# Attention's first maxima moved into the projection's block, and its turned results into the scores' banks

## The chip, the cores and the metric

The kernel runs on one core of a Trainium2 chip. The metric is device time in microseconds: the median of several runs, 970.52 us for the kernel before.

## The reference

A macaron layer on x of 2 x 1024 tokens with 256 features: half a mixture of experts, attention, half a mixture of experts again, each behind a layer norm.

```python
x = x + 0.5 * _L0_ffn_ref(_layernorm(x), Wg, w1, w2)     # 8 experts, top 2, capacity 1.25
x = x + _L0_attn_ref(_layernorm(x), Wq, Wk, Wv, Wo)
x = x + 0.5 * _L0_ffn_ref(_layernorm(x), Wg, w1, w2)
```

Attention has 16 heads of 16 features over 4 key heads. With q and k turned by position (rope):

```python
scores = einsum('bhqd,bhkd->bhqk', q, k) * scale
scores = scores + slopes[:, None, None] * minimum(pos_k - pos_q, 0)
scores = where(pos_k > pos_q, -inf, scores)
weights = softmax(scores)
out = einsum('bhqk,bhkd->bhqd', weights, v) @ Wo
```

The change touches attention alone.

## The kernel before

The program is a row of blocks: `ffn` "a", `project`, `attend`, `project_out`, `ffn` "b". In a block each engine has its own list of instructions, written out in Python, with semaphores between the lists. A block ends when all engines have come to the end of their lists; only then does the next block begin on any of them.

`project` (lines 710 to 1037) normalises X in four chunks of 512 tokens, multiplies by Wq, Wk and Wv (line 910 for q and k, line 922 for v), applies rope on VectorE and GpSimd (lines 1025, 869, 876) and stores q and k in DRAM, each as a rounded part and its rest (lines 838, 842). `load_group` (line 1040) brings them back, for one group at a time, into `qt` and `kt`, with eight DMAs on the SyncE queue. A group is one key head of one batch row, with its 4 query heads; there are 8. Group 0 is loaded after the second chunk's stores, group 1 after the third's, group 2 after the fourth's.

`attend` needs each query's largest score before it takes exponentials, so that they don't overflow. It computes the scores twice:

- *Maxima.* `max_unit` multiplies queries by keys into one of four PSUM banks, `ring`, with a second pair of matmuls that hides the future on the diagonal (`hide_future`, line 1218). `reduce_unit` on VectorE takes the row maximum (lines 1374 and 1370). A group has 40 such units, in 12 rounds. At a group's end `finish_shifts` joins them (lines 1380 to 1386), `turn_shifts` transposes the result on TensorE, `copy_shifts` takes it out of the bank (line 1394), and SyncE writes it by DMA into rows of `qt` (line 1181), so that the next score matmul subtracts it by itself.
- *Rounds.* For group n, round r, `exp_unit` computes scores with keys on the partitions into one of three banks, `score` (lines 1245, 1249), ScalarE takes the exponential into `probs` (lines 1345, 1348), and `v_round` multiplies by v (line 1265) into the one bank `oT`. A full round has four scores; they take the three banks in turn, so the fourth waits for the first one's exponential. Between two scores stand maxima units of group n + 1 (of n + 2 from round 7 on).
- *Results.* A group's sums are complete in two halves. ScalarE copies a half to SBUF (`copy_sums`, line 1337), TensorE turns it with four transposes (`turn_out`, line 1283) in round 2 or round 6, and VectorE divides (`write_out`, lines 1402 and 1405) and writes it to `attended`. Here the transposes use a bank of `ring`, which VectorE's multiply gives back.

Before the rounds can start there is a prelude: all 40 maxima of group 0, its shifts, and 16 units of group 1 (rounds 7 to 11). In the kernel before it is the first thing in `attend`, ahead of the loop over groups:

```python
            pe.wait_ge(loaded[0], 16 * GROUP_LOADS)
            for r in MAX_ORDER:
                maxima(0, r)
            turn_shifts(0)
            pe.wait_ge(loaded[1], 16 * GROUP_LOADS)
            for r in range(AHEAD, NR):
                maxima(1, r)
```

`ring_uses` writes out the order in which units, shifts and results take the ring's banks; both engines read the table.

Of the kernel before, what the change touches and what calls it, by code (L numbers as in the profile page):

```python
# [1 line left out]

# [14 lines left out]
P = 128  # L17
# [693 lines left out]
def project(nc, X, x_dram, Wq, Wk, Wv, consts, held, q_dram, k_dram, qt, kt, v_all, loaded, norm):  # L711
# [8 lines left out]
    with ExitStack() as ctx:  # L720
# [87 lines left out]
        def _(sp):  # L808
# [25 lines left out]
            for c in range(CHUNKS):  # L834
# [91 lines left out]

        @block.scalar
# [55 lines left out]
        def _(dve):  # L983
# [11 lines left out]
            dve.memset(blank[:, :], 1.0).then_inc(s_blank, 1)  # L995
            normalise_group(0)
# [31 lines left out]
            for c in range(CHUNKS + 1):  # L1028
# [6 lines left out]
                if c + 2 < CHUNKS:  # L1035
                    normalise_group(c + 2)

# [48 lines left out]
def ring_uses():  # L1086
# [12 lines left out]
    for n in range(GROUPS):  # L1099
        for r in range(NR):  # L1100
            maxima(maxima_of(n, r), r)
            if r == TURN_HIGH and n:
# [3 lines left out]
            if r == TURN_SHIFTS and n + 1 < GROUPS:  # L1106
                uses.append(("shifts", n + 1))
# [5 lines left out]
TURNS = {u: k for k, u in enumerate(u for u in USE if u[0] != "max")}  # L1113


def attend(nc, X, x_dram, held, q_dram, k_dram, qt, kt, v_all, attended, Wo, wraw, loaded):

    RING, SCORES, NPROBS = 4, 3, 4
    with ExitStack() as ctx:
# [9 lines left out]
        identf, masks = held  # L1129
# [3 lines left out]
        piecemax = sb("a_piecemax", [P, PARITY, 2, QT_TILES, 2], F32)  # L1133
        shift = sb("a_shift", [P, PARITY, 2 * QT_TILES], F32)

        shiftp = sb("a_shiftp", [P, 2, PARITY, SHIFT_ROWS, 2 * QT_TILES], F32R)
        shiftT = sb("a_shiftT", [PARITY * SHIFT_ROWS * 2 * QT_TILES, P], F32R)
        osb = sb("a_osb", [P, 2, BANK], F32)
        rsum = sb("a_rsum", [P, 2, BANK // P, GROUP], F32)

        ring = [ps(f"a_ring{i}", [P, BANK]) for i in range(RING)]
        score = [ps(f"a_score{i}", [P, BANK]) for i in range(SCORES)]
        oT = ps("a_oT", [P, BANK])

        x_in = sem("a_x_in")

        filled = [sem(f"a_filled{i}") for i in range(PARITY)]
# [475 lines left out]
```

## Time and profile before

| | us |
|---|---|
| median of 3 runs (965.06 to 971.95) | 970.52 |
| the profiled execution | 968.03 |
| its span, first to last instruction | 965.9 |
| busy: TensorE (PE) | 840.0 (87%) |
| busy: VectorE (DVE) | 550.4 (57%) |
| busy: ScalarE (ACT) | 468.9 (49%) |
| busy: GpSimd (POOL) | 238.0 (25%) |

Times in rows are microseconds from the span's start unless marked ns. A row of the timeline gives start, duration, engine, line and operation, output and inputs, how many instructions it joins, and in brackets how long the engine was idle ahead of it and what ended that. A busy PE is not PE at its peak, as the ends of its matmuls are modelled. SPq is the queue of DMAs that SyncE issues.

### The profile page before, as it was taken

To read this page: it belongs to the slowest core of one execution; us is meant where nothing else is said; L and a number is where in the kernel's file an instruction comes from. 1 tells how busy PE (TensorE), PEld (TensorE's weight loads), DVE (VectorE), ACT (ScalarE), POOL (GpSimd) and SP (SyncE) were. 2 spreads that over 40 slices of the span, in tenths; PEclk is the share of its full clock that TensorE was granted. 3 is DMA by queue.
4 is the path that set the end of the run, shared out by engine and by line. 5 is a ranking of instruction groups with operands and counts; after the bars stand their busy time and mean duration, and the time that the engine had idled before them with its cause. 6 is when DMAs were issued, how large, how long until landed. Compare 5 with 4: busy or idle time off the path is not lost. (4 is left out here: it accounts for less than half of the span.)

```text
span 965.9 us, 18087 instructions
## 1 busy us (share of the span) xinstructions
PE 840.0 (87%) x6604; PEld 707.2 (73%) x6604; DVE 550.4 (57%) x1297; ACT 468.9 (49%) x1041; POOL 238.0 (25%) x194
## 2 busy tenths in 40 slices
PE   6379999999992891899999999887469999999993
PEld 6279999999992671555555554367359999999993
DVE  6754465444541571988889887037754554444640
ACT  6134455444542431057767777746224554444540
POOL 0135334454321173000000000000043334543322
PEclk9999999999997695579999999986569999999997
DMA  9315444464415549122223000005524443654414
GB/s 321 119 50 136 126 116 89 100 141 126 74 18 120 131 139 253 38 42 52 52 52 100 3 3 2 2 1 163 186 55 127 119 90 90 140 132 123 80 19 114
DMA packets 61177, 92.76 MB, mean 96 GB/s; under 512 B 8376, under 2 KB 49976, under 8 KB 60152
## 3 DMA queue, kind: packets, MB, share of 16 engines
q1 hardware_dynamic: 45768, 71.12, 24.6%
q0 software_dynamic: 15360, 20.98, 13.2%
q8 instruction: 31, 0.51, 0.2%
q14 instruction: 18, 0.15, 0.1%
HBM read 68.62 MB, written 27.53 MB: 100 GB/s over the span
## 5 line engine op out<-in xcount | busy, mean ns | idle before, releaser
L1348 ACT ACTIVATE a_probs<-a_score 128x512 f32<-128x512 f32 (+1 forms) x256 | 126.1, 580 | 60.0 <-PE a_score L1218 45.5
L1374 DVE TENSOR_REDUCE a_piecemax<-a_ring 128x1 f32<-128x512 f32 (+1 forms) x256 | 149.0, 649 | 4.7 <-PE a_ring L1230 2.5
L1230 PE MATMUL a_ring<-kt,qt 50*128 50x512 f32 (+3 forms) x384 | 127.8, 449 | 20.9 <-PEq L720 18.9
L663 DVE SCALAR_TENSOR_TENSOR hlo_b<-up_b,hhi_b 128x320 fp32r<-128x320 f32 x128 | 62.9, 491 | 75.4 <-ACT hhi_b L507 72.4
L663 DVE SCALAR_TENSOR_TENSOR hlo_a<-up_a,hhi_a 128x320 fp32r<-128x320 f32 x128 | 62.9, 492 | 75.3 <-ACT hhi_a L507 72.3
L1249 PE MATMUL a_score<-qt,kt 52*128 52x512 f32 (+1 forms) x256 | 100.9, 466 | 4.8 <-ACT a_probs L1348 3.7
L319 POOL DMA_INDIRECT accumulated<-ysb_b,row_out_b x40 | 62.8, 1569 | 129.4 <-ACT ysb_b L515 105.4
L319 POOL DMA_INDIRECT accumulated<-ysb_a,row_out_a x40 | 62.6, 1566 | 129.4 <-ACT ysb_a L515 105.4
L1230 PEld LDWEIGHTS a_ring<-kt,qt 50*128 50x128 f32 x384 | 70.6, 209 | 30.2 <-issue 19.2
L430 PE MATMUL down_a<-w2hi_a,hhi_a 128*128 128x256 f32 x320 | 92.3, 288 | 0.0
L430 PE MATMUL down_b<-w2hi_b,hhi_b 128*128 128x256 f32 x320 | 92.3, 288 | 0.0
L430 PE MATMUL down_b<-w2hi_b,hlo_b 128*128 128x256 f32 x320 | 90.5, 283 | 0.0
L430 PE MATMUL down_b<-w2lo_b,hhi_b 128*128 128x256 f32 x320 | 90.5, 283 | 0.0
L430 PE MATMUL down_a<-w2lo_a,hhi_a 128*128 128x256 f32 x320 | 90.5, 283 | 0.0
L430 PE MATMUL down_a<-w2hi_a,hlo_a 128*128 128x256 f32 x320 | 90.5, 283 | 0.0
L411 PE MATMUL up_b<-xthi_b,w1hi_b 128*128 128x320 f32 x256 | 80.3, 314 | 0.9 <-DVE xtlo_b L655 0.9
L411 PE MATMUL up_a<-xthi_a,w1hi_a 128*128 128x320 f32 x256 | 80.2, 313 | 0.9 <-DVE xtlo_a L655 0.9
L411 PE MATMUL up_b<-xtlo_b,w1hi_b 128*128 128x320 f32 x256 | 80.0, 312 | 0.0
L411 PE MATMUL up_b<-xthi_b,w1lo_b 128*128 128x320 f32 x256 | 80.0, 312 | 0.0
L411 PE MATMUL up_a<-xtlo_a,w1hi_a 128*128 128x320 f32 x256 | 79.9, 312 | 0.0
L411 PE MATMUL up_a<-xthi_a,w1lo_a 128*128 128x320 f32 x256 | 79.9, 312 | 0.0
L1249 PEld LDWEIGHTS a_score<-qt,kt 52*128 52x128 f32 x256 | 45.0, 188 | 47.4 <-ACT a_probs L1348 35.6
(273 smaller groups left out, 2084.9 us busy)
## 6 DMA issues: line engine op xcount, KB each, us to landing
w1raw_a<-in_L_ffn_w SPq DMA_DIRECT2D x8, 1024.0 KB, 6.5
w2raw_a<-in_L_ffn_w SPq DMA_DIRECT2D x8, 1024.0 KB, 5.7
w1raw_b<-in_L_ffn_w SPq DMA_DIRECT2D x8, 1024.0 KB, 6.3
w2raw_b<-in_L_ffn_w SPq DMA_DIRECT2D x8, 1024.0 KB, 5.5
qt<-q_parts SPq DMA_DIRECT2D x16, 256.0 KB, 5.1
X<-in_L_attn_x SPq DMA_DIRECT2D x4, 512.0 KB, 5.6
normalised<-xn_a SPq DMA_DIRECT2D x4, 512.0 KB, 12.1
X<-accumulated SPq DMA_DIRECT2D x4, 512.0 KB, 5.9
```

The costliest lines, as they stand in the source:

```text
L319: pool.indirect_dma_start(out=acc[:, :], out_offset=bass.IndirectOffsetOnAxis(ap=row_out[:, e * ROWTILES + r:e * ROWTILES + r + 1], axis=0 ...
L411: mm = pe.matmul(o, w[:, k, f * P:(f + 1) * P], x[:, a:a + HALFCAP], start=(n == 0), stop=(n == 3 * KD - 1))
L430: mm = pe.matmul(o, h[:, f, r * P:(r + 1) * P], w[:, f, :], start=(n == 0), stop=(n == 3 * KF - 1))
L663: dve.scalar_tensor_tensor(hlo[:, f, a:a + HALFCAP], up[i % 4][:, 0:HALFCAP], 0.0, hhi[:, f, a:a + HALFCAP].bitcast(F32), ALU.max, ALU.sub ...
L1230: mm = pe.matmul(bank[:, at * w:(at + 1) * w], qt[lane:lane + MROWS, 2 * m + q, i * P:(i + 1) * P], kt[lane:lane + MROWS, m, k0:k0 + w], s ...
L1249: mm = pe.matmul(bank[:, 0:w], keys, qt[lane:lane + KROWS, 2 * n + p, q0:q0 + w], start=True, stop=True, skip_group_check=True)
L1348: act.activation(to[:, p, par, :], score[k % SCORES][:, 0:w], ACT.Exp).then_inc(expd, 1)
L1374: dve.tensor_reduce(piecemax[:, par, p, i:i + 1, k0 // BANK], ring[use % RING][:, 0:w], AX.X, ALU.max, negate=True).then_inc(emptied, 1)
```

## The change

The PSUM banks and what the maxima need are made once, outside the blocks (`banks`, and a `Maxima` object `mx` that holds the functions named above, their tiles and their semaphores). Then:

1. The prelude stands at the end of `project`'s lists: TensorE's and VectorE's parts behind the last chunk, the shift DMAs of group 0 behind the last loads on SyncE, where the load of group 3 also moves. `project`'s own tiles use the same banks.
2. The turned results go to a bank of the scores' three instead of the ring. ScalarE copies them to a new SBUF tile `orow` in the same round, behind its exponentials; VectorE takes the reciprocals from there one round later; GpSimd multiplies and writes `attended`, between its copies of v.

```diff
-        turn = [ps(f"p_turn{i}", [P, BANK]) for i in range(KD)]
-        halves = [[ps(f"p_half{i}{h}", [P, BANK]) for h in range(2)] for i in range(2)]
-        vps = ps("p_v", [P, BANK])
+        turn, vps = mx.ring[1:1 + KD], mx.ring[1 + KD]
+        halves = [banks[0:2], banks[2:4]]
...
+            load_group(sp, q_dram, k_dram, qt, kt, KV_HEADS - 1, loaded)
             for i in range(2):
                 for n in range(2):
                     sp.wait_ge(s_store[i][n], 16 * PARTS * CHUNKS // 2)
-            sp.wait_ge(s_load, 16)
+            mx.place_shifts(sp, 0)
+            sp.wait_ge(mx.shift_in, 16 * PARITY)
...
+            pe.wait_ge(loaded[0], 16 * GROUP_LOADS)
+            pe.wait_ge(s_load, 16)
+            pe.wait_ge(s_vout, CHUNKS)
+            for r in MAX_ORDER:
+                mx.fill_round(pe, 0, r)
+            mx.turn_shifts(pe, 0)
+            pe.wait_ge(loaded[1], 16 * GROUP_LOADS)
+            for r in range(AHEAD, NR):
+                mx.fill_round(pe, 1, r)
...
+            for r in MAX_ORDER:
+                mx.reduce_round(dve, 0, r)
+            mx.finish_shifts(dve, 0, USE["max", 0, AHEAD - 1, EACH[AHEAD - 1] - 1, 0])
+            mx.copy_shifts(dve, 0)
+            for r in range(AHEAD, NR):
+                mx.reduce_round(dve, 1, r)
...
+def score_uses():
+
+    uses = []
+    for n in range(GROUPS):
+        for r in range(NR):
+            uses.extend(("exp", n, r, x, par) for x in range(EACH[r]) for par in range(PARITY))
             if r == TURN_HIGH and n:
                 uses.append(("out", n - 1, 1))
             if r == TURN_LOW:
                 uses.append(("out", n, 0))
-            if r == TURN_SHIFTS and n + 1 < GROUPS:
-                uses.append(("shifts", n + 1))
     uses.append(("out", GROUPS - 1, 1))
     return {u: k for k, u in enumerate(uses)}
...
+            def write_out(n, c):
+                pool.wait_ge(s_rsum, 2 * n + c + 1)
+                H = BANK // P
+                m = orow[:, c, :].rearrange("p (i h d) -> p i h d", i=H, h=GROUP)
+                d = attended[:, c * H:(c + 1) * H, n * GROUP * HD:(n + 1) * GROUP * HD]
+                pool.tensor_tensor(d.rearrange("p i (h d) -> p i h d", h=GROUP), m[:, :, :, 0:HD],
+                                   rsum[:, c, :, :].rearrange("p i (h o) -> p i h o", o=1)
+                                   .to_broadcast([P, H, GROUP, HD]), ALU.mult).then_inc(attended_ok, 1)
...
             def turn_out(n, c):
-                use = USE["out", n, c]
-                pe.wait_ge(emptied, use - RING + 1)
+                k = SCORE_USE["out", n, c]
+                pe.wait_ge(expd, k - SCORES + 1)
                 pe.wait_ge(osb_ok, 2 * n + c + 1)
...
+            def copy_out(n, c):
+                act.wait_ge(out_turned, 2 * n + c + 1)
                 if n:
-                    act.wait_ge(turned, TURNS["out", n - 1, c] + 1)
-                act.copy(osb[:, c, :], oT[:, :]).then_inc(osb_ok, 1)
+                    act.wait_ge(attended_ok, 2 * (n - 1) + c + 1)
+                act.copy(orow[:, c, :], score[SCORE_USE["out", n, c] % SCORES][:, :]).then_inc(expd, 1)
...
+                    if r == TURN_HIGH and n:
+                        copy_out(n - 1, 1)
+                    if r == TURN_LOW:
+                        copy_out(n, 0)
...
+            def invert_sums(n, c):
+                dve.wait_ge(expd, SCORE_USE["out", n, c] + 1)
+                dve.reciprocal(rsum[:, c, :, :], orow[:, c, :].rearrange("p (i h d) -> p i h d", h=GROUP, d=2 * HD)[
+                    :, :, :, HD]).then_inc(s_rsum, 1)
```

How the instructions stand. VectorE at the projection's end, before (`p_terms` are rope's products; the two branches are the block's end; `a_ring` holds maxima scores):

```order
L1025 TENSOR_TENSOR p_terms<-p_half,p_tables 128x512 x4
L1025 TENSOR_TENSOR p_terms<-p_half,p_tables 64x512 x2
L720 UNCONDITIONAL_BRANCH
L1363 UNCONDITIONAL_BRANCH
L1415 MEMSET a_piecemax 128x64
L1416 MEMSET a_shiftp 128x128
L1374 TENSOR_REDUCE a_piecemax<-a_ring 128x1 x12
L1370 TENSOR_REDUCE a_piecemax<-a_ring 128x2 x4
```

And after, first the same place (`bank` is one of the four banks that are now made outside):

```order
L1042 TENSOR_TENSOR p_terms<-bank,p_tables 128x512 x4
L1042 TENSOR_TENSOR p_terms<-bank,p_tables 64x512 x2
L1226 TENSOR_REDUCE a_piecemax<-a_ring 128x1 x12
L1222 TENSOR_REDUCE a_piecemax<-a_ring 128x2 x4
L1226 TENSOR_REDUCE a_piecemax<-a_ring 128x1 x8
L1222 TENSOR_REDUCE a_piecemax<-a_ring 128x2 x4
```

then the end of the prelude, where the two branches of the block's end now stand:

```order
L1246 CAST a_shiftT<-a_ring 64x128
L1226 TENSOR_REDUCE a_piecemax<-a_ring 128x1 x12
L1222 TENSOR_REDUCE a_piecemax<-a_ring 128x2 x4
L721 UNCONDITIONAL_BRANCH
L1463 UNCONDITIONAL_BRANCH
L1226 TENSOR_REDUCE a_piecemax<-a_ring 128x1 x8
```

The block's end has moved from ahead of the 56 reductions of the prelude to behind them.

ScalarE in rounds 6 and 7 of group 0, before (`a_probs` takes the exponentials, one score bank after the other):

```order
L1348 ACTIVATE a_probs2<-a_score2 128x512
L1348 ACTIVATE a_probs2<-a_score0 128x512
L1348 ACTIVATE a_probs2<-a_score1 128x512
L1348 ACTIVATE a_probs2<-a_score2 128x512
L1348 ACTIVATE a_probs3<-a_score0 128x512
L1348 ACTIVATE a_probs3<-a_score1 128x512
L1348 ACTIVATE a_probs3<-a_score2 128x512
L1348 ACTIVATE a_probs3<-a_score0 128x512
```

And after (the scores' banks are now `bank0` to `bank2`):

```order
L1443 ACTIVATE a_probs2<-bank2 128x512
L1443 ACTIVATE a_probs2<-bank0 128x512
L1443 ACTIVATE a_probs2<-bank1 128x512
L1443 ACTIVATE a_probs2<-bank2 128x512
L1432 COPY a_orow<-bank0 128x512
L1443 ACTIVATE a_probs3<-bank1 128x512
L1443 ACTIVATE a_probs3<-bank2 128x512
L1443 ACTIVATE a_probs3<-bank0 128x512
L1443 ACTIVATE a_probs3<-bank1 128x512
```

A copy out of `bank0` stands behind round 6, and the third score of round 7 is the next to take that bank.

VectorE in rounds 4 to 8 of one group, before:

```order
L1374 TENSOR_REDUCE a_piecemax<-a_ring 128x1 x12
L1380 TENSOR_REDUCE a_shift<-a_piecemax 128x32
L1384 CAST a_shiftp<-a_shift 128x2x16
L1386 TENSOR_TENSOR a_shiftp<-a_shift,a_shiftp 128x2x16
L1402 RECIPROCAL a_rsum<-a_ring 128x16
L1405 TENSOR_TENSOR attended<-a_ring,a_rsum 128x4x64
L1374 TENSOR_REDUCE a_piecemax<-a_ring 128x1 x8
```

And after:

```order
L1226 TENSOR_REDUCE a_piecemax<-a_ring 128x1 x12
L1232 TENSOR_REDUCE a_shift<-a_piecemax 128x32
L1236 CAST a_shiftp<-a_shift 128x2x16
L1238 TENSOR_TENSOR a_shiftp<-a_shift,a_shiftp 128x2x16
L1226 TENSOR_REDUCE a_piecemax<-a_ring 128x1 x4
L1467 RECIPROCAL a_rsum<-a_orow 128x16
L1226 TENSOR_REDUCE a_piecemax<-a_ring 128x1 x4
L1246 CAST a_shiftT<-a_ring 64x128
L1226 TENSOR_REDUCE a_piecemax<-a_ring 128x1 x4
```

The multiply is gone, and the reciprocal stands one round later and reads SBUF.

## Rows read from the trace of the kernel before

**Rows 1.** the page's 40 slices: TensorE's granted clock in tenths

```profile
PEclk9999999999997695579999999986569999999997
```

**Rows 2.** timeline of VectorE and TensorE at the projection's end

```profile
358.33 3.67 DVE L1025 TENSOR_TENSOR p_terms<-p_half,p_tables 128x512 f32<-128x512 f32 x6 [3.30 <-POOL p_rot L869]
...
381.56 1.22 PE L1230 MATMUL a_ring<-kt,qt 50*128 50x512 f32 x4 [18.92 <-PEq L720]
```

**Rows 3.** timeline of the SyncE queue, and issues to landing (last column) of those two

```profile
362.42 0.58 SPq L1052 DMA_DIRECT2D qt<-q_parts  x1
qt<-q_parts SPq DMA_DIRECT2D x1, 128.0 KB, 5.1
...
373.72 0.95 SPq L842 DMA_DIRECT2D k_parts<-p_rot  x1
k_parts<-p_rot SPq DMA_DIRECT2D x1, 128.0 KB, 7.3
```

**Rows 4.** stretches: from:to, length, busy us per engine, PEclk, DMA share, GB/s

```profile
384.00:402.00 18.00, 18.00 (x91) 12.07 (x89) 18.00 (x35) 0.00 (x0) 0.00 (x0) 0.50 0.31 66
...
381.56:413.77 32.21, 29.08 (x140) 18.89 (x141) 30.40 (x60) 1.25 (x1) 1.14 (x4) 0.50 0.38 83
413.77:422.40 8.63, 8.63 (x69) 4.96 (x68) 6.11 (x12) 4.49 (x9) 0.00 (x0) 0.50 0.19 33
422.40:607.00 184.60, 181.44 (x1890) 95.23 (x1888) 157.31 (x310) 135.31 (x283) 1.76 (x6) 1.00 0.14 35
```

**Rows 5.** timeline of ACT, VectorE and TensorE, where the rounds begin

```profile
381.53 1.28 ACT L1348 ACT_TABLE_LOAD   x1 [14.17 <-PEq L720]
...
413.02 1.94 DVE L1370 TENSOR_REDUCE a_piecemax<-a_ring 128x2 f32<-128x512 f32 x4
...
413.84 0.77 PE L1249 MATMUL a_score<-qt,kt 52*128 52x512 f32 x1
```

**Rows 6.** timeline at the end of attention

```profile
635.67 0.63 PE L1283 MATMUL a_ring<-a_identf,a_osb 128*128 128x128 f32 x4 [0.80 <-ACT a_osb L1337]
636.33 0.26 DVE L1402 RECIPROCAL a_rsum<-a_ring 128x16 f32<-128x16 f32 x1 [12.78 <-PE a_ring L1283]
636.62 0.42 DVE L1405 TENSOR_TENSOR attended<-a_ring,a_rsum 128x256 f32<-128x256 f32 x1
...
637.60 0.66 PE L1476 MATMUL o_turn<-a_identf,attended 128*128 128x128 f32 x2 [1.31 <-PEq L1119]
```

**Rows 7.** rounds 6 and 7 of group 0; two waits and a copy from 425 to 595

```profile
429.33 0.50 PE L1249 MATMUL a_score<-qt,kt 52*128 52x512 f32 x1
...
430.57 0.50 PE L1249 MATMUL a_score<-qt,kt 52*128 52x512 f32 x1
431.00 0.65 PE L1283 MATMUL a_ring<-a_identf,a_osb 128*128 128x128 f32 x4
...
432.58 0.49 PE L1249 MATMUL a_score<-qt,kt 52*128 52x512 f32 x1
...
433.76 0.50 PE L1230 MATMUL a_ring<-kt,qt 50*128 50x512 f32 x1 [0.20 <-DVE attended L1405]
433.83 0.50 PE L1249 MATMUL a_score<-qt,kt 52*128 52x512 f32 x1
429.93 2.06 ACT L1348 ACTIVATE a_probs<-a_score 128x512 f32<-128x512 f32 x4 [0.60 <-PE a_score L1249]
PEld a_score L1249 <- ACT a_probs L1348: 23.0, 39, 0.8
L1337 ACT COPY a_osb<-a_oT 128x512 f32<-128x512 f32 x13 | 7.6, 586 | 0.0
```

**Rows 8.** VectorE's small instruction alone and beside GpSimd's, in the projection

```profile
310.91 0.17 DVE L52 TENSOR_SCALAR p_nwt<-p_veps 128x4 f32<-128x4 f32 x1
...
343.87 3.79 POOL L869 TENSOR_TENSOR p_rot<-p_terms 128x512 f32<-128x512 f32 x3
...
346.48 1.22 DVE L52 TENSOR_SCALAR p_nwt<-p_veps 128x4 f32<-128x4 f32 x1
```

More of the change, by code:

```diff
@@ L1 @@
 from contextlib import ExitStack
+from dataclasses import dataclass
 import numpy as np
@@ L708, with project @@
 LANES = (0, 64)
-def project(nc, X, x_dram, Wq, Wk, Wv, consts, held, q_dram, k_dram, qt, kt, v_all, loaded, norm):
+def project(nc, X, x_dram, Wq, Wk, Wv, consts, held, q_dram, k_dram, qt, kt, v_all, loaded, norm, mx, banks):
     assert CT == LNT
@@ L1101, in ring_uses @@
             maxima(maxima_of(n, r), r)
+            if r == TURN_SHIFTS and n + 1 < GROUPS:
+                uses.append(("shifts", n + 1))
+    return {u: k for k, u in enumerate(uses)}
+def score_uses():
[3 more added lines that the diff above has]
+            uses.extend(("exp", n, r, x, par) for x in range(EACH[r]) for par in range(PARITY))
             if r == TURN_HIGH and n:
@@ L1119, in attend @@
+def attend(nc, X, x_dram, held, q_dram, k_dram, qt, kt, v_all, attended, Wo, wraw, loaded, mx, banks):
+    SCORES, NPROBS = 3, 4
     with ExitStack() as ctx:
@@ L1127, in sem @@
             return ctx.enter_context(nc.semaphore(name))
-        identf, masks = held
+        identf = held[0]
         vg = sb("a_vg", [P, 2, QT_TILES, 2 * HD], F32)
         probs = [sb(f"a_probs{i}", [P, GROUP, BANK], F32) for i in range(NPROBS)]
[L1133 to L1137, printed above, removed]
         osb = sb("a_osb", [P, 2, BANK], F32)
         rsum = sb("a_rsum", [P, 2, BANK // P, GROUP], F32)
-        ring = [ps(f"a_ring{i}", [P, BANK]) for i in range(RING)]
-        score = [ps(f"a_score{i}", [P, BANK]) for i in range(SCORES)]
-        oT = ps("a_oT", [P, BANK])
+        orow = sb("a_orow", [P, 2, BANK], F32)
+        ring, score, oT = mx.ring, banks[0:SCORES], banks[SCORES]
+        RING = len(ring)
         x_in = sem("a_x_in")
-        filled = [sem(f"a_filled{i}") for i in range(PARITY)]
-        turned = sem("a_turned")
-        emptied = sem("a_emptied")
+        emptied, shift_in = mx.emptied, mx.shift_in
         scored = [sem(f"a_scored{i}") for i in range(PARITY)]
         expd = sem("a_expd")
-        s_blank = sem("a_blank")
-        s_fin = sem("a_fin")
-        shifts_ok = sem("a_shifts_ok")
-        shift_in = sem("a_shift_in")
         pv = sem("a_pv")
@@ L1160, in attend @@
         s_rsum = sem("a_rsum")
-        def max_count(m, r, x):
-            at = MAX_ORDER.index(r)
-            return UNITS * m + sum(EACH[q] for q in MAX_ORDER[:at]) + x + 1
+        out_turned = sem("a_out_turned")
+        orow_ok = sem("a_orow_ok")
+        attended_ok = sem("a_attended_ok")
         def exp_count(n, r, x):
@@ L1176, in _ @@
         def _(sp):
[L1177 to L1185 removed]
             for n in range(GROUPS):
[L1187 removed]
+                if n:
+                    mx.place_shifts(sp, n)
                 if n + KV_HEADS < GROUPS:
@@ L1251, in exp_unit @@
                 if q0 == j * P:
[L1252 removed]
+                    mx.hide_future(pe, bank, 0, w, 1, p, lane, scored[par])
                 else:
@@ L1421, in _ @@
-            copy_shifts(0)
-            for r in range(AHEAD, NR):
-                maxima(1, r)
+            def invert_sums(n, c):
+                dve.wait_ge(expd, SCORE_USE["out", n, c] + 1)
+                dve.reciprocal(rsum[:, c, :, :], orow[:, c, :].rearrange("p (i h d) -> p i h d", h=GROUP, d=2 * HD)[
+                    :, :, :, HD]).then_inc(s_rsum, 1)
             for n in range(GROUPS):
@@ L1456, in project_out @@
         alo = sb("o_alo", [P, 2, KD, P], F32R)
-        turn = [ps(f"o_turn{i}", [P, BANK]) for i in range(2)]
-        acc = [ps(f"o_acc{i}", [P, BANK]) for i in range(2)]
+        turn, acc = banks[0:2], banks[2:4]
         s_whi = sem("o_whi")
```

267 lines of the change are left out of this document (141 added, 126 removed).

## The prediction

> **What bounds the kernel now.** I read the 40 slices of the page first, and in them the row of TensorE's (PE's) granted clock: it falls to half in the middle of the span, in the 16th and 17th slice of 24.1 us each, between the projection and attention [rows 1]. A clock at half there means a PE that had stopped. Next I read the timeline around it [rows 2]. VectorE (DVE) ends its last product of the projection at 358.33 + 3.67 = 362.00, and the first maxima matmul starts at 381.56 after 18.92 us of idle, so PE stopped at 362.64. Nothing is computed on these two engines for 19 us.
>
> The hole has two reasons, and the rows of the DMA queue part them [rows 3]. The eighth load of group 0, which the first maxima need, is issued at 362.42 and lands 5.1 us later, at 367.5. From there on their data is in place. But they stand in the next block, and the projection's block ends only when its last store has landed: issued at 373.72, 7.3 us to landing, so 381.0. The next block's first instruction follows 0.5 us later. From 367.5 to 381.5 the maxima wait for a block's end and for nothing else.
>
> Then I read the stretches [rows 4]. From 381.56 to 413.77 DVE is busy 30.40 of 32.21 us: the first maxima (56 units, one reduction each) go at DVE's pace, at a granted clock of 0.50 (1.2 GHz). The first 8.63 us of the rounds of attention still run at 0.50, with PE busy throughout; from 422.40 to 607 the clock is full and PE is busy 181.44 of 184.60, DVE 157.31, ACT (ScalarE) 135.31. So in the body of attention PE is the bound.
>
> **The change, part by part.** The sum is made against the profiled execution's own 968.03 us (a span of 965.9 and 2.1 around it). The median of the three runs is 970.52, 2.5 above; I carry the difference over to that median.
>
> *Part 1, the first maxima move.* The 56 units keep their instructions; only what stands ahead of them changes. PE now waits for group 0's load, the masks and the copy of v (all long there or early), so its first matmul goes at about 367.6 instead of 381.56: 13.95 us earlier. DVE is free since 362.00. PE has then been idle for 5 us instead of 19; the clock was already at 0.50 in the idle, and I keep it there, so the stretch keeps its length: 381.56 to the end of the last reduction, 413.02 + 1.94 = 414.96, is 33.4 us [rows 5]. It ends at 401.0. Group 1's load, needed at the 41st unit (about 391), stands in the queue ahead of the store that landed at 381.0. The two memsets fall into DVE's wait for X at the projection's start. On the SyncE queue, group 3's load and the two shift DMAs now stand ahead of the block's end; the shift rows are copied at about 392 and have 9 us to land before DVE is done.
>
> *What the move costs.* Before, PE began attention's rounds at 413.8 while DVE still reduced the last units until 414.96. Now a block's end lies between: DVE's end, then a seam. The seam after attention shows its price, 636.62 + 0.42 = 637.04 to 637.60, 0.56 us [rows 6]. So the rounds start at 401.0 + 0.55 = 401.6 instead of 413.8: a gain of 12.2 us of the 13.95. The Exp table load, 1.28 us at the head of ACT's block [rows 5], was hidden under the maxima and now stands at the start of the rounds. PE's first score takes 0.77 us there, so the first exponential is at most 0.5 us late, and PE has two more scores of that length, with maxima between them, to issue before it wants that bank again: nothing.
>
> *Part 2, the turned results in the scores' banks.* Per group and half, PE's four transposes stay (0.65 us); ACT gains a copy of 128x512 from PSUM, which I price by its twin, the copy of the sums, at 0.586 us; DVE loses a reciprocal and a multiply (0.26 + 0.42 and a gap: 0.71); GpSimd (POOL) gains the multiply. That is 16 x 0.59 = 9.4 us for ACT, 16 x 0.71 = 11.4 off DVE (less 16 short reciprocals). What is on the path? Round 6 of group 0 [rows 7]: the fourth score matmul starts at 430.57, when ACT has emptied the first score's bank; the transposes follow at 431.00 and the value matmuls behind them, and round 7 begins at 432.58. ACT's four exponentials end at 429.93 + 2.06 = 431.99; the transposes end at 431.65. So the copy runs from 432.0 to 432.6, in the 0.6 us for which ACT idles before every round, and the next exponential can't come before 433.1. Round 7's third score, the one that needs the copied bank, comes behind the first (432.58 + 0.49 = 433.07) and two maxima: the copy is hidden with some 0.5 us to spare. In round 2 the scores are fewer and the room is larger. Cost taken: 0; bounds: 0 and the whole of transposes and copy in PE's path, 0.65 + 0.58 = 1.23 us for each of 15 places.
>
> What is DVE's relief worth? PE waits for the multiply once per group, 0.20 us in round 7, but that round's fourth score starts 433.83 - 432.58 = 1.25 us after its first, against 430.57 - 429.33 = 1.24 in round 6 without that wait: it is ACT's exponential that sets it. Relief taken: 0; at most 14 x 0.71 = 9.9.
>
> *GpSimd beside DVE.* A DVE instruction of 128x4 elements that took 0.17 us alone took 1.22 while GpSimd was at work [rows 8]. The Trainium skill states this as a rule (SBUF — State Buffer, "Who interferes with whom"): VectorE and GpSimd share a pair of SBUF ports under an exclusive lock, which a small SBUF-to-SBUF instruction in a fast mode, or one with two SBUF inputs, has to wait for, while a reduction does not. The rows agree, and it speaks against new GpSimd work; by the rule alone up to 14 x 0.64 = 9 us of DVE would be held, about what it is relieved of, so it takes from the relief and adds nothing to the sum. By the order, GpSimd's multiply runs beside reductions from PSUM in rounds 4 and 8; the three small instructions on the shifts stand after round 6.
>
> *Part 3, the tail of attention.* After the last transposes (end 636.30) DVE ended at 637.04. Now ACT copies (0.58), DVE inverts (0.26 at most), GpSimd multiplies 256 elements: by three of its instructions of 512 elements in 3.79 us, 1.26 each [rows 8], that is 0.63. With three hand-overs of 0.05 the end comes at 636.30 + 1.62 = 637.92: 0.9 us later. Bounds 0.5 and 1.6 (the multiply at the whole 1.26).
>
> Sum: -12.2 + 0 + 0.9 = -11.3. Own time 968.0 to 956.7; on the median, 970.5 to 959.2.
>
> **The rivals.**
>
> *R1, the clock comes back sooner.* With 5 us of idle instead of 19, PE could be at full clock when the rounds begin; the 8.63 us at half clock would shrink by up to half, 4.3 us: 955. Against it: from 384 to 402 PE shows as busy 18.00 of 18.00 us and the clock stays at 0.50 [rows 4]; it rose only 8.6 us into the rounds. The Trainium skill (TensorE: Matmul & The Clock Gate, "What's actually happening") says that the default is throttled and that activity releases the throttle; by that alone the clock would be up early in the maxima and the rounds would start at full clock. The trace does not agree for these maxima.
>
> *R2, DVE's relief is worth something.* If DVE's lag after round 6 did hold PE, up to 9.9 us more come back: 949. Against it stands the equal length of rounds 6 and 7.
>
> *R3, the seam costs more.* The rounds start after a pause of PE, and if the clock then stays at half for 4 to 8 us longer, or the maxima's stretch grows beside the projection's last work and stores, 2 to 5 us are lost: a gain of 6 to 9, 963.
>
> *R4, slower.* A turned result holds one of three score banks until ACT has copied it. If ACT is late there, PE's next round waits with transposes and copy in its path: 15 x 1.23 = 18.5 us, and 970.5 - 11.3 + 18.5 = 978. It decides from 0.75 us a place (11.3 / 15). For it: PE already waits 23.0 us for ACT's exponentials on its score loads, the longest such row of attention [rows 7]. Against it: ACT's idle of 0.60 us ahead of each round is as long as the copy.
>
> *R5, nothing moves.* If something else than the block's end held the first maxima (the load landing later beside the stores), the gain is the part of 13.95 that is left; the load's landing at 367.5 in a row speaks against it. It goes into R3.
>
> **How the numbers follow.** Forecast 0.61, R1 0.10, R2 0.06, R3 with R5 0.19, R4 0.04. A measurement of this kernel tells about 1% (9.7 us) from no change; the forecast's 11.3 is only just beyond. Own range of the forecast: part 1 within 1.5, the tail -0.4 to +0.7, the runs' spread of 7 us around it: 955 to 963. R1 and R2 take the low end to 951, R3 the high end to 966; R4 is left out. Faster by over 1%: 0.50 of the forecast's 0.61, with R1 and R2 0.66. Within 1%: 0.30. Slower: 0.04, all of it R4.
>
> **What would show it.** The profile after should show the first maxima matmul 5 us after the last matmul of the projection, at about 367.6; the last reduction ahead of the block's end at about 401; the first score 0.6 us behind it; 16 copies of about 0.59 us on ACT and 16 multiplies of 0.6 to 1.3 us on GpSimd; rounds 6 and 7 as long as before; a seam after attention 0.9 us longer. I am wrong if the maxima start later than 370, if the clock is at full in their stretch, if the third score of round 7 waits for the copy, or if a group of the body takes over 0.3 us more or less than before.

## The result, and the profile after

The changed kernel takes 956.0 us, the median of 4 runs (954.0 to 957.6), beside 968.7 for the kernel before in the same comparison; the ratio is 0.987, with a 95% interval of 0.982 to 0.991. Measured a second time, on another occasion, it took 956.1 us at a ratio of 0.985 (0.981 to 0.988). The forecast was 959.2 with a range of 951 to 966, most of the chance on faster by over 1%. The profiled execution took 955.3 us with a span of 953.1, where the one before had 968.0 and 965.9: 12.8 us less.

The slices of the page, which answer to [rows 1]. TensorE's (PE's) granted clock still drops to half in the middle, in the 16th and 17th slice, now of 23.8 us each:

```profile
PEclk9999999999998686599999999986579999999997
```

The timeline from the projection's last product to the first exponentials (start, length, engine, line, operation; in brackets the idle time ahead of it and what ended it). It answers to [rows 2] and [rows 5]:

```profile
363.79 0.28 PE L925 MATMUL a_ring<-p_whi,p_xtlo 128*128 128x64 f32 x1
...
366.78 1.22 PE L1197 MATMUL a_ring<-kt,qt 50*128 50x512 f32 x4 [2.71 <-DMA qt<-q_parts]
...
367.61 1.88 DVE L1226 TENSOR_REDUCE a_piecemax<-a_ring 128x1 f32<-128x512 f32 x3 [4.82 <-PE a_ring L1197]
...
398.17 1.94 DVE L1222 TENSOR_REDUCE a_piecemax<-a_ring 128x2 f32<-128x512 f32 x4
400.40 1.28 ACT L1443 ACT_TABLE_LOAD   x1 [34.30 <-PEq L721]
400.43 0.76 PE L1360 MATMUL bank<-qt,kt 52*128 52x512 f32 x1 [1.20 <-PEq L721]
...
401.69 1.08 ACT L1443 ACTIVATE a_probs<-bank 128x512 f32<-128x512 f32 x2
```

Four numbers matter here. The idle of 18.92 us ahead of the first maxima [rows 2] has become 2.71, and what ends it is a load of queries, no longer a block's end. The first maxima start at 366.78 instead of 381.56, 14.78 us earlier. From there to the end of the last reduction, 398.17 + 1.94 = 400.11, are 33.33 us (before 33.40). And the first score follows 0.32 us after that end, where before it had stood 1.12 us ahead of it [rows 5].

The same stretches as in [rows 4] (from:to, length, busy us of PE, its weight loads, VectorE, ScalarE and GpSimd, granted clock, DMA share, GB/s):

```profile
366.78:400.43 33.65, 29.38 (x141) 18.93 (x142) 31.34 (x60) 0.03 (x1) 2.50 (x3) 0.50 0.71 171
400.43:409.47 9.04, 9.04 (x70) 5.26 (x70) 5.49 (x9) 6.06 (x10) 0.91 (x3) 0.50 0.62 131
409.47:594.50 185.03, 183.26 (x1887) 95.92 (x1883) 152.09 (x297) 141.15 (x294) 9.70 (x20) 1.00 0.15 35
```

The maxima still run at a clock of 0.50 (1.2 GHz), and so do the first 9.04 us of attention's rounds (8.63 before). In the body PE stays the bound, 183.26 of 185.03 us; VectorE (DVE) has less, ScalarE (ACT) and GpSimd (POOL) have more.

The new work, as groups of instructions from 412 to 583 us (count, busy us, mean ns of one, idle ahead):

```profile
L1426 ACT COPY a_osb<-bank 128x512 f32<-128x512 f32 x13 | 7.6, 587 | 0.0
L1329 POOL TENSOR_TENSOR attended<-a_orow,a_rsum 128x256 f32<-128x256 f32 x12 | 7.4, 621 | 167.8 <-DVE a_rsum L1467 167.8
L1432 ACT COPY a_orow<-bank 128x512 f32<-128x512 f32 x12 | 7.2, 602 | 0.0
L1467 DVE RECIPROCAL a_rsum<-a_orow 128x16 f32<-128x16 f32 x12 | 2.9, 243 | 0.0
```

The copy of a turned result takes 602 ns, and its twin, the copy of the sums, 587 (586 was the price taken). POOL's multiply takes 621 ns (priced at 0.63 us in the tail).

The waits of PE's weight loads in the same stretch (what waits, for what: us in all, times, longest), and, in the second fence, a line of the same view of the kernel before:

```profile
PEld bank L1360 <- ACT a_probs L1443: 25.8, 46, 0.8
...
PEld bank L1356 <- ACT a_probs L1440: 3.8, 6, 0.6
PEld bank L1356 <- ACT a_orow L1432: 3.7, 6, 0.6
...
PEld bank L1386 <- ACT a_probs L1443: 1.8, 6, 0.3
```

```profile
PEld a_score L1245 <- ACT a_probs L1345: 7.5, 12, 0.6
```

This list misleads. By its names, a wait for the new copy has appeared, 3.7 us in 6 places, beside 6 waits for an exponential, where the kernel before had 12 waits for an exponential: 3.8 + 3.7 = 7.5. But the 6 are the first scores of round 3, and what holds them is not the copy. Rows of the timeline in group 2, after and then before:

```profile
464.61 0.85 PE L1376 MATMUL bank<-a_probs,a_vg 128*32 128x384 f32 x8
464.71 0.58 ACT L1432 COPY a_orow<-bank 128x512 f32<-128x512 f32 x1
465.39 0.18 PEld L1356 LDWEIGHTS bank<-qt,kt 52*128 52x128 f32 x1 [0.62 <-ACT a_orow L1432]
...
466.07 0.47 PE L1360 MATMUL bank<-qt,kt 52*128 52x512 f32 x1
```

```profile
476.77 1.09 ACT L1345 ACTIVATE a_probs<-a_score 128x512 f32<-128x512 f32 x2 [1.06 <-PE a_score L1218]
...
477.66 0.85 PE L1265 MATMUL a_oT<-a_probs,a_vg 128*32 128x384 f32 x8
...
478.44 0.18 PEld L1245 LDWEIGHTS a_score<-qt,kt 52*128 52x128 f32 x1 [0.62 <-ACT a_probs L1345]
```

In both kernels the score's weights come 0.78 us behind the start of the value products (`a_vg`) and after the same idle of 0.62 us. The exponential that is named before had ended 0.58 us earlier (477.86); the copy that is named after happens to end 0.1 us earlier. By the order in which the banks are taken, this score needs the bank that round 2's first exponential gave back. The copied bank is next taken by the first score of round 4, at 466.07, which is 0.77 us behind the copy's end. Behind round 6 it is the third score of round 7, 0.75 us behind the copy's end in groups 0 to 5 and 0.51 in groups 6 and 7. Only in round 4 of group 7 does the score follow the copy at once, after 0.05 us. So 14 of the 15 places in the rounds have room left. The last line of the list shows the turning, which now waits for a bank of the scores, 0.3 us each time.

The rounds themselves, by the starts of their first scores. Round 7 of group 1 lasts 2.67 us in both kernels (449.66 - 446.99, before 462.71 - 460.04); round 6, which ends with the turning, 3.31 against 3.25. So it is in every group: round 6 grows by 0.05 to 0.07 us and every other round keeps its length within 0.02. The exceptions are rounds 1 and 2 of group 0 (+0.04 and +0.19; the clock rises in the second), round 9 of group 3 (+0.28), and rounds 3 and 4 of group 7, where the score is held by the copy and the loss comes back (+0.08, -0.08).

The end of attention, which answers to [rows 6]:

```profile
623.38 0.63 PE L1386 MATMUL bank<-a_identf,a_osb 128*128 128x128 f32 x4 [0.80 <-ACT a_osb L1426]
624.04 0.58 ACT L1432 COPY a_orow<-bank 128x512 f32<-128x512 f32 x1 [0.81 <-PE bank L1386]
624.66 0.25 DVE L1467 RECIPROCAL a_rsum<-a_orow 128x16 f32<-128x16 f32 x1 [13.12 <-ACT a_orow L1432]
624.99 0.62 POOL L1329 TENSOR_TENSOR attended<-a_orow,a_rsum 128x256 f32<-128x256 f32 x1 [12.76 <-DVE a_rsum L1467]
...
625.96 0.66 PE L1520 MATMUL bank<-a_identf,attended 128*128 128x128 f32 x2 [1.96 <-PEq L1266]
```

From the end of the last turn, 624.01, to the next matmul are 1.95 us, where there were 1.31: 0.64 more.

Where the 12.75 us of the span came from: -14.78 (start of the maxima), +1.37 (from first maxima to first score: 33.65 against 32.28), +1.12 (first score to the end of the last turn: 223.57 against 222.45), +0.64 (the tail), -1.10 (all that follows, which the change leaves alone but for where its PSUM banks are made: 327.18 against 328.28).

### The profile page after: what moved, and what is told of

Read it like the earlier page. It is cut to its first block and busy times, and to the rows that moved or that the text cites. A ratio compares the mean times of both kernels' runs of the same rounds, so it can differ in the third digit from the quotient of the medians.

```text
span 953.1 us, 18103 instructions
## 1 busy us (share of the span) xinstructions
PE 842.5 (88%) x6604; PEld 707.7 (74%) x6604; DVE 545.0 (57%) x1281; ACT 476.4 (50%) x1057; POOL 248.0 (26%) x210
## 5 line engine op out<-in xcount | busy, mean ns | idle before, releaser
L1443 ACT ACTIVATE a_probs<-bank 128x512 f32<-128x512 f32 (+1 forms) x256 | 126.0, 579 | 24.7 <-PE bank L1185 13.6
L1360 PE MATMUL bank<-qt,kt 52*128 52x512 f32 (+1 forms) x256 | 101.1, 467 | 5.7 <-ACT a_probs L1443 3.7
L1360 PEld LDWEIGHTS bank<-qt,kt 52*128 52x128 f32 x256 | 45.1, 189 | 50.9 <-ACT a_probs L1443 36.2
L1376 PE MATMUL bank<-a_probs,a_vg 128*32 128x512 f32 (+3 forms) x768 | 79.6, 501 | 0.2 <-ACT a_probs L1440 0.2
```

Source lines behind the costliest of these rows:

```text
L1360: mm = pe.matmul(bank[:, 0:w], keys, qt[lane:lane + KROWS, 2 * n + p, q0:q0 + w], start=True, stop=True, skip_group_check=True)
L1376: mm = pe.matmul(oT[2 * HD * hh:2 * HD * (hh + 1), q0 - c * BANK:q0 - c * BANK + w], vg[:, n % 2, j, :], probs[r % NPROBS][:, hh, 0:w], st ...
L1443: act.activation(to[:, p, par, :], score[k % SCORES][:, 0:w], ACT.Exp).then_inc(expd, 1)
```

## The experiments

The theory: the move is the whole gain, by the start of the maxima alone; the results' part costs about 1 us (the tail and the eight rounds 6) and gives nothing back. The rivals: the relief of VectorE carries part of the gain; ACT's copy is on the edge of costing; the clock could be had back.

All kernels in one table, from their traces. "First maxima" and "first score" are starts, "clock" is the time from the first score to the rise to 1.0, "tail" goes from the end of the last turn to the next matmul.

| kernel | first maxima | first score | between | clock | rounds to last turn | tail | span |
|---|---|---|---|---|---|---|---|
| before | 381.56 | 413.84 | 32.28 | 8.6 | 222.45 | 1.31 | 965.9 |
| after | 366.78 | 400.43 | 33.65 | 9.0 | 223.57 | 1.95 | 953.1 |
| e11_after (again) | 365.77 | 399.44 | 33.67 | 10.0 | 223.90 | 1.96 | 952.8 |
| e1_move_only | 366.21 | 399.84 | 33.63 | 10.3 | 223.26 | 1.31 | 952.1 |
| e2_results_only | 381.83 | 414.02 | 32.19 | 8.4 | 225.88 | 1.95 | 969.0 |
| e4_copy_thrice | 368.11 | 401.77 | 33.66 | 10.1 | 230.81 | 2.94 | 962.8 |
| e6_warm | 366.34 | 449.40 | 83.06 | 8.0 | 231.87 | 1.95 | 1011.2 |
| e7_seam | 368.83 | 401.88 | 33.05 | 7.4 | 221.92 | 1.31 | 952.6 |
| e12_seam (again) | 366.83 | 399.89 | 33.06 | 9.7 | 222.97 | 1.31 | 952.7 |
| e8_late | 392.62 | 426.28 | 33.66 | 9.0 | 223.53 | 1.95 | 978.9 |
| e9_warm512 | 369.66 | 403.89 | 34.23 | 9.3 | 223.64 | 1.95 | 956.7 |
| e10_warm256 | 366.45 | 400.11 | 33.66 | 9.0 | 223.41 | 1.96 | 952.4 |

### The two parts alone

The move alone, from the changed kernel: attention's results go back into the ring, and DVE reads and multiplies them there (the helpers of POOL and ACT go):

```diff
-                k = SCORE_USE["out", n, c]
-                pe.wait_ge(expd, k - SCORES + 1)
+                use = USE["out", n, c]
+                pe.wait_ge(emptied, use - RING + 1)
...
-                    mm = pe.transpose(score[k % SCORES][:, i * P:(i + 1) * P], osb[:, c, i * P:(i + 1) * P],
+                    mm = pe.transpose(ring[use % RING][:, i * P:(i + 1) * P], osb[:, c, i * P:(i + 1) * P],
```

> The maxima of group 0 and the first of group 1 stand at the end of the projection as in the changed kernel, but attention's results are turned in the ring, and read and multiplied by VectorE, as before. Theory (the move is the whole gain, the results' part only costs): the first maxima product starts 14.8 us earlier than before, every round has its length of before, round 6 loses the 0.05 to 0.06 us that it gained in the changed kernel, and the turn at the end lasts 1.30 us instead of 1.95; so the time is 954.9 us, 1.1 us under the changed kernel, and 13.9 us under the kernel before. Rival (VectorE's relief carries part of the gain): this kernel is slower than the changed one by 2 us or more, 958 us or above, with rounds longer than there.

Measured: 955.35 us, ratio 0.985 (0.982 to 0.988). That is 0.65 us under the changed kernel by the medians, less than either is known to, so the times don't decide; the traces do. From first maxima to first score it has 33.63 us like the changed kernel, its tail is back to 1.31 us, its round 6 is 0.05 to 0.06 us shorter in each of groups 0 to 6, round 9 of group 3 is 0.28 us shorter, and no round is longer but for those of the clock (round 2 of group 0, +0.56) and the pair in group 7 that cancels. The theory holds; the rival, rounds that are longer without DVE's relief, doesn't.

The results' part alone, with the prelude back at the head of attention:

```diff
+            pe.wait_ge(loaded[0], 16 * GROUP_LOADS)
+            for r in MAX_ORDER:
+                mx.fill_round(pe, 0, r)
+            mx.turn_shifts(pe, 0)
+            pe.wait_ge(loaded[1], 16 * GROUP_LOADS)
+            for r in range(AHEAD, NR):
+                mx.fill_round(pe, 1, r)
             for n in range(GROUPS):
                 pe.wait_ge(shift_in, 16 * PARITY * (n + 1))
```

> The prelude stands in attention's block as before; only the results take the new way (turned in a bank of the scores, copied by ScalarE, multiplied by GpSimd). Theory: the prelude starts within 0.6 us of before, rounds are as long as before but for 0.05 us in round 6 of each group, and the turn at the end lasts 0.65 us longer: 969.8 us, 1.1 us over the kernel before, which no measurement tells from 0. Rival 1 (VectorE's relief pays in every group): 0.6 us or more a group, 963 us or less. Rival 2 (the copy holds the bank of the scores): over 1 us a group, 977 us or more.

Measured: 971.72 us, ratio 1.002 (0.999 to 1.004): no change, as the theory has it; both rivals are out. The prelude starts at 381.83. Against before, round 6 is 0.05 to 0.06 us longer in each of groups 0 to 6, round 9 of group 3 0.28, the tail 0.64. Its span is 3.1 us over that of before, and 2.7 of that stand in one place that neither theory had: the clock falls once more inside the last group's rounds (columns as above):

```profile
620.35:627.18 6.83, 6.51 (x25) 1.90 (x24) 0.25 (x1) 3.67 (x8) 0.60 (x1) 0.50 0.00 0
```

### The start of the maxima, by itself

The changed kernel, with PE held until every load and store of the projection has landed:

```diff
+            pe.wait_ge(loaded[KV_HEADS - 1], 16 * GROUP_LOADS)
+            for i in range(2):
+                for n in range(2):
+                    pe.wait_ge(s_store[i][n], 16 * PARTS * CHUNKS // 2)
             pe.wait_ge(loaded[0], 16 * GROUP_LOADS)
```

> The changed kernel, but TensorE begins the prelude only when every load of queries and keys that the projection starts and every store of it has landed, where the changed kernel waits for group 0's queries and keys alone. Theory (the gain is the earlier start and nothing else): the first maxima product moves from 366.8 us to the landing of the last load, 382 to 386 us, the prelude keeps its 33.3 us and the rounds their lengths, and the time rises by the same 15 to 19 us, to 970 to 975 us. Rival (part of the gain is that the block ends behind the prelude, with the barrier, the stores and the loads under it, whenever the prelude starts): the time rises by clearly less than the start moves, 3 us or more less.

Measured: 980.9 us in its one run. Two rows of its trace, the first maxima and the stretch of the prelude:

```profile
392.62 1.22 PE L1201 MATMUL a_ring<-kt,qt 50*128 50x512 f32 x4 [30.99 <-DMA qt<-q_parts]
```

```profile
392.62:426.28 33.66, 29.38 (x141) 18.93 (x142) 31.34 (x60) 0.04 (x1) 0.04 (x1) 0.50 0.01 1
```

The last load lands at 392.6, later than the 382 to 386 expected: group 3's load now ends the projection's queue. But the start moved by 25.84 us, the first score by 25.85, the end of the last turn by 25.81 and the span by 25.8. Loads and stores that run beside the prelude (a DMA share of 0.71 in the changed kernel, 0.01 here) don't lengthen it, 33.65 and 33.66 us. The start is the gain, one for one.

### How much room ACT's copy has

Two further copies of the same bank into spare buffers, ahead of the one that counts:

```diff
+                for s in spare:
+                    act.copy(s[:, c, :], score[SCORE_USE["out", n, c] % SCORES][:, :])
                 act.copy(orow[:, c, :], score[SCORE_USE["out", n, c] % SCORES][:, :]).then_inc(expd, 1)
```

> The changed kernel with two further copies of the same bank by ScalarE, into spare buffers, ahead of the copy that counts: each of the 16 places holds ScalarE and the bank 1.2 us longer; the result is the same. Theory (the copy that the change adds just fits into the room there is, some 0.75 us a place, of which 0.59 are used): about 1.0 us is lost at each place where the wait for the bank already showed (8 places, round 6), less at the others: 6 to 17 us slower than the changed kernel, 962 to 973 us. Rival 1 (ScalarE has ample room beside TensorE, so that the copy's size says nothing): at most 2 us slower, 958 us. Rival 2 (no room at all, every copy is paid in full and the relief of VectorE pays the first one back): 19 us slower, 975 us.

Measured: 964.9 us in its one run. The time falls into what the theory expected, and the theory is wrong all the same. Against the changed kernel, the place behind round 6 costs 0.10 to 0.12 us in round 7 of seven groups (0.28 in group 5). The place behind round 2 costs 0.26 to 0.27 in round 3 of groups 1 to 6, and 0.98 in group 7, where the changed kernel had no room left. That is 3.6 us in the rounds for 1.2 us more at each place, and the tail is 0.99 longer. The other 5 us of the span are in the main a later first score (1.34), 3.3 in rounds 5 and 6 of the last group, with the clock at 0.50 from 609.9 to 620.1, and 0.5 in group 0, where the clock rises later. So the copies cost about 4.6 us, between the 2 of rival 1 and the 6 of the theory, and the 1.0 us at each place behind round 6, on which the theory rested, is not there. The copy doesn't just fit: 0.75 us were left behind it. The waits show what became of the 1.2 us:

```profile
PEld bank L1361 <- ACT a_orow L1435: 4.8, 12, 0.6
```

PE now does wait for the copy at all 12 places of the stretch, 4.8 us in all (at each the score starts 0.05 us behind the copy's end), and the rounds grew by about half of that there, 6 x 0.38 = 2.3. That PE would have waited the rest for ACT's exponentials anyway is likely and not shown. Of the two kinds of place the one behind round 2 costs more than twice the other.

### The clock over the prelude

Can the clock be held at 1.0 over the prelude, so that the rounds begin at full speed? Three kernels add products that nothing reads. The first puts 9 of 128 rows into PE's wait for the load, and one of 128 rows ahead of each unit:

```diff
+            for k in range(9):
+                pe.matmul(mx.ring[0][:, :], whi[:, k % KD, 0:P], xthi[(CHUNKS - 1) % 2][:, k % KD, :], start=True, stop=True)
...
+                    for par in (1, 0):
+                        pe.matmul(banks[0][:, :], whi[:, 0, 0:P], xthi[(CHUNKS - 1) % 2][:, 0, :], start=True, stop=True)
+                        mx.max_unit(pe, m, r, x, par)
```

> The changed kernel with products added that nothing reads: 9 of 128 rows by 512 columns while TensorE waits for the first queries and keys, and one ahead of each of the prelude's 56 units, into a bank of the scores that is written anew later. Question: why the granted clock stays at 0.5 (1.2 GHz) over the prelude, and what the first 9 us of rounds lose by it. Theory 1 (denser work on TensorE keeps the clock at 1.0): a unit then takes TensorE 0.3 + 0.23 us, still under VectorE's 0.59 us, the prelude keeps its 33.3 us, rounds start at 1.0, and the time falls by about 4 us, to 952 us. Theory 2 (the clock falls all the same): each product costs 0.43 us at 0.5 on the engine that is nearly full there, 56 x 0.43 = 24 us at the most: 965 to 980 us.

Measured: 1013.4 us in its one run, far outside both theories. The clock stayed at 1.0 to 372.03 (365.10 in the changed kernel) and was then at 0.50 to the end of the prelude, so theory 1 is wrong. The price was not 24 us but 49, and the timeline at 0.50 says why:

```profile
425.46 0.29 PEld L938 LDWEIGHTS bank<-p_xthi,p_whi 128*128 128x128 f32 x1 [0.44 <-issue]
425.46 0.79 PE L938 MATMUL bank<-p_xthi,p_whi 128*128 128x512 f32 x1
...
426.18 0.28 PEld L1205 LDWEIGHTS a_ring<-kt,qt 50*128 50x128 f32 x1 [0.44 <-issue]
426.19 0.79 PE L1205 MATMUL a_ring<-kt,qt 50*128 50x512 f32 x1
```

Each weight load now comes after 0.44 us of idle, when the product ahead of it is nearly through; a product comes every 0.72 us, a unit every 1.45, where the prelude's own come every 0.6. Products of 128 rows and of 50 rows in turn run one after the other.

So the next two use the maxima's own operands, one product in each lane behind a unit's first half, 512 or 256 columns wide:

```diff
+                    mx.max_unit(pe, m, r, x, 1)
+                    for lane in LANES:
+                        pe.matmul(banks[lane // 64][:, 0:512], qt[lane:lane + MROWS, 2 * m, 0:P],
+                                  kt[lane:lane + MROWS, m, 0:512], start=True, stop=True, skip_group_check=True)
+                    mx.max_unit(pe, m, r, x, 0)
```

> As the kernel with whole-row products in the prelude, but the 56 products that nothing reads are made of the maxima's own operands (50 rows by 512 columns, lanes in turn), so that TensorE keeps one kind of tile. Theory 1 (what cost 0.87 us a unit at full clock there was the change between products of 128 rows and of 50 rows; dense products of one kind keep the clock at 1.0 until the rounds): prelude 33 to 36 us, rounds start at 1.0, 952 to 956 us. Theory 2 (the clock falls whatever fills TensorE with 50-row products): 0.2 to 0.43 us a unit more at 0.5, 967 to 980 us.

> The same with products of 256 columns. Theory 1: clock at 1.0 over the prelude, 951 to 954 us. Theory 2: clock at 0.5, 0.1 to 0.22 us a unit more, 961 to 969 us.

Measured: 958.9 and 954.6 us, one run each. The prelude's stretch, first with 512 columns, then with 256:

```profile
369.66:403.89 34.23, 31.05 (x197) 25.38 (x198) 31.70 (x60) 0.03 (x1) 1.44 (x3) 0.50 0.69 167
```

```profile
366.45:400.11 33.66, 30.13 (x198) 22.82 (x198) 31.34 (x60) 0.04 (x1) 1.36 (x3) 0.50 0.68 169
```

The clock is at 0.50 in both, so theory 1 is out for this kind of product too; with the same 9 products ahead of the prelude it fell at 368.80 and 364.69 here, so what had held it to 372.03 stays open. But theory 2's price is wrong as well: 56 products of 512 columns cost 0.58 us in all (34.23 against 33.65), of 256 columns 0.01. Of the 3.46 us by which the first of the two begins its rounds later than the changed kernel, 2.88 are the load: it landed late there, and the first maxima start at 369.66. Two rows of its timeline show where the products went:

```profile
371.53 0.62 PE L1207 MATMUL a_ring<-kt,qt 50*128 50x512 f32 x1
371.54 0.62 PE L939 MATMUL bank<-kt,qt 50*128 50x512 f32 x1
```

Products of the two lanes start 0.01 us apart and run side by side. That gives a second result: with 56 more products at half the clock (197 matmuls in the stretch where there were 141), the prelude keeps its length. It is bound by DVE, 31.34 of 33.66 us, so a full clock should not shorten it; no run here had the clock up over the whole prelude, so that is not shown. What the half clock costs is in the first 9 us of the rounds, and nothing tried here brought it back.

### The end of the block elsewhere

The move alone, with the end of the projection's block at the turn of the shifts; group 1's first units stand in attention:

```diff
             mx.turn_shifts(pe, 0)
-            pe.wait_ge(loaded[1], 16 * GROUP_LOADS)
-            for r in range(AHEAD, NR):
-                mx.fill_round(pe, 1, r)
```

> The move alone, with the end of the projection's block put at the turn of the first shifts instead of behind the whole prelude: group 0's 40 units, the turn and its copy stand in the projection, group 1's first 16 units and the placing of the shifts in attention. Theory (the end of a block costs 0.3 to 0.6 us wherever it stands, and ScalarE's table load of 1.28 us, which lies in front of the first exponential where the block ends behind the prelude, is hidden here): the first exponential stands 0.5 us earlier behind its scores than in the move alone and the gap of PE in front of the first scores is gone, but 0.6 us is paid in the middle of the prelude: between 0.6 us less and 0.3 us more than the move alone, 954.5 to 955.6 us. Rival (the engines meet at a point where VectorE and TensorE both have work queued, so the end costs more there than behind the last unit): 1 us or more over the move alone, 956.3 us or above.

Measured: 954.59 us, ratio 0.986 (0.982 to 0.990). In the trace:

```profile
392.85 0.28 DVE L1240 CAST a_shiftT<-a_ring 64x128 fp32r<-64x128 f32 x1 [0.63 <-PE a_ring L1202]
...
393.42 1.28 ACT L1422 ACT_TABLE_LOAD   x1 [25.90 <-PEq L721]
...
393.60 1.22 PE L1191 MATMUL a_ring<-kt,qt 50*128 50x512 f32 x4 [0.79 <-PEq L721]
```

The seam costs 0.47 us here (393.13 to 393.60), the table load lies beside the maxima, and from first maxima to first score are 33.05 us instead of 33.65: 0.6 us less, the best that was expected. Whether that shows in the time was asked of it and the changed kernel side by side, in one comparison:

> The changed kernel itself once more, beside the version with the end of the block at the turn of the shifts, on one chip. Theory: 954 to 958 us; what moves one profile against another is where the first queries and keys land (366.2 to 369.7 us in the profiles so far) and whether the clock falls to 0.5 inside the last group's rounds.

> The move alone with the end of the block at the turn of the shifts, a second time. Theory: 1.6 us under the changed kernel (1.0 us from the results' part left out, 0.6 us from the prelude), which may well be within what runs of one kernel differ by; in the trace the time from the first maxima product to the first scores is 33.0 to 33.1 us, against 33.6 us in the changed kernel. Rival: no difference in either.

Measured: 956.12 us for the changed kernel, ratio 0.985 (0.981 to 0.988), and 956.15 for the other, 0.985 (0.981 to 0.988). The 33.06 us came again, the 1.6 us didn't. The two profiles have spans of 952.8 and 952.7 us. In the second the first maxima start 1.06 us later (365.77 and 366.83) and what follows attention lasts 1.00 longer (327.54 and 328.54), which together is about what it gains elsewhere (0.61 in the prelude, 0.93 in the rounds, 0.65 in the tail). So the version with the move alone and the earlier end of the block is better in its trace, by 0.6 us in the prelude, 0.64 in the tail and some 0.7 in the rounds (0.4 in the eight rounds 6, 0.28 in round 9 of group 3), and not shown to be better in time.

## Why the prediction was right, and which steps missed

Its cause was right: a block's end held maxima whose data had landed, and the gain is that time, one for one (e1, e2, e8). Point by point:

- **The start.** Put at 367.6, it was 366.78 (and 365.77 to 369.66 in the seven other kernels that start there by the same wait): the term of 13.95 us measured 14.78, and the difference is no more than one profile has against another. What the row showed [rows 3], a load that lands some 5 us after its issue, is what the first maxima wait for now.
- **The prelude and the seam.** Length kept, 33.4 predicted and 33.3 found; the seam, 0.55, was 0.32. Together 1.75 us were taken off the gain and 1.37 were lost. R3 and R5, a dearer seam or a later load, are out.
- **The clock, R1.** Kept at 0.50 through the prelude, and 9.04 us into the rounds (predicted: as before, 8.6). In twelve kernels the rise came 7.4 to 10.3 us after the first score. The Trainium skill (TensorE: Matmul & The Clock Gate, "What's actually happening") has activity release the throttle; the trace of the changed kernel agrees for the rounds, and does not for 33.65 us of maxima with PE busy 29.38 of them, nor for the same maxima with a second product beside each. By that rule alone the time would have been 955; that the 956.0 measured lies near it is chance, as the clock did not come back.
- **ACT's copy and R4.** Cost 0 predicted, 0.05 to 0.07 us a group found, in the turning; the price of the copy was right (602 ns, 586 taken). The room was put at some 0.5 us in round 7 and larger in round 2. It is 0.75 us in round 7 and hardly larger in the other place, 0.77, with none there in group 7. With 1.2 us more (e4), the place that was called the larger is the dearer one, 0.26 against 0.12; ACT catches up within the next round. The step that missed is that all other rounds stay as they were: round 9 of group 3 is 0.28 us longer in every kernel with the results' part but e4, and in none without it (e1, e7, e12). With it group 3 takes 0.36 us more than before, over the 0.3 that the prediction had named as a sign of being wrong. ACT's first exponential starts late there; what holds it stays open.
- **DVE's relief, R2.** Worth 0 as predicted: the wait of 0.20 us for the multiply [rows 7] is gone, and round 7 is as long as it was.
- **POOL beside DVE.** Nothing was added for it, and there was nothing: the rounds in which the multiplies run, 4 and 8, keep their length within 0.02 in groups 0 to 5.
- **The tail.** 0.9 predicted, 0.64 found. The chain of copy, reciprocal and multiply was priced right: it ends 1.60 us after the last turn (625.61 - 624.01), where 1.62 were put. What missed is the seam behind it, which was kept at 0.56 and is 0.35 (625.61 to 625.96).
- **What follows attention.** Not in the sum, and 1.10 us shorter. Nothing there was changed but where the PSUM banks are made, and in the twelve kernels it took 326.95 to 328.54 us, so this is taken as scatter.

By its own terms: -14.78 + 1.37 + 0.64 = -12.77 where the sum had -11.3; what the rounds lost (1.12) and the scatter behind them (1.10) were not in the sum, and that they cancel is luck.

## What to carry to other kernels

Where an engine stands idle at a block's end, look for the row in which the next block's first operand lands; what lies between the two can be had by moving the work over the seam, and by no more than that. A name in a list of waits is not yet a wait: look whether what it names ended just ahead, whether the instruction needs it, and whether the rounds grew. The room of a copy on an engine that isn't the bound is the time from its end to the instruction that takes its bank, place by place; a longer copy then shows what is lost once the room is used up.

## What the hardware showed that was not expected

- Products of 128 rows and of 50 rows in turn cost 0.72 us apiece at 1.2 GHz, each weight load idle for 0.44 us first, while 50-row products of two lanes ran side by side (starts 0.01 us apart, 56 more products for 0.58 us). The Trainium skill (TensorEngine Tiling (Array Packing), "Key Properties") says both: a change of the tiling mode drains TensorE, and different tiles can load weights and multiply in parallel. The traces agree.
- In eight kernels the first maxima went with the landing of one load, and their start varied by 3.9 us between the profiles (365.77 to 369.66), though the kernels store and load alike up to there. Most of that is the load's issue (360.18 to 364.31), not its 5 to 6 us to landing.
- In three of the twelve kernels (e2, e4, e6) the clock fell to 0.50 inside the last group's rounds, which have no maxima beside them, and that cost 2.7, 3.3 and 8.8 us. The rounds of e6 are those of the changed kernel, instruction for instruction, so the code of the rounds alone doesn't decide it. That the spread of the runs comes from here is likely, and was not shown.
- The rise of the clock came at nearly one instant, 409.06 to 409.62 us, in five kernels whose rounds began between 399.44 and 401.88 (in two others of that span, e1 and e4, at 410.1 and 411.9). In seven kernels (the changed one, e1, e7 and e9 to e12) the stretch at 0.50 lasted the same 44.37 us from fall to rise, though their first scores lay between 399.44 and 403.89. So a start that was 0.99 us earlier (e11) was only 0.55 us ahead when the clock was up: time gained in front of a rise was worth about half there.
